# Two waits of a recurrence's state scan, listed in the other order

### Which function is being tuned?

```python
def cell(h, x):
    gi = x @ W_ih + b_ih
    gh = h @ W_hh + b_hh
    i_r, i_z, i_n = jnp.split(gi, 3, axis=-1)
    h_r, h_z, h_n = jnp.split(gh, 3, axis=-1)
    r = jax.nn.sigmoid(i_r + h_r)
    z = jax.nn.sigmoid(i_z + h_z)
    n = jnp.tanh(i_n + r * h_n)
    h_new = (1.0 - z) * n + z * h
    return (h_new, h_new)
...
x = x + attention(scan(cell, cond_2048, x), ...)
x = x + ffn(mix(x, ...), ...)
```

### Which lines change?

The wait for the tanh of z moves from ahead of the loop over the halves to behind the wait for the tanh of n, in the first half.

```diff
-                dve.wait_ge(z_gate, t + 1)
                 for half, chunks in enumerate(HALF_CHUNKS):
                     dve.wait_ge(n_gate, 2 * t + 1 + half)
+                    if half == 0:
+                        dve.wait_ge(z_gate, t + 1)
                     dve.tensor_tensor_scan(flat(h_parts[:, chunks]), flat(h_coef[:, chunks]),
                                            h_cells[:, H_CELLS * half:H_CELLS * half + H_CELLS], 0.0, ALU.mult, ALU.add
                                            ).then_inc(h_done, 1)
```

### What does the profiler show before the change?

One profiled execution on the slowest core, in us unless ns is written; L12 is line 12 of the kernel. 1 busy time (PEld: TensorE's weight loads), 2 busy tenths in 40 slices (PEclk: granted clock), 3 DMA queues, 4 the chain that ended last, 5 costly groups with the idle time before them and its releaser, 6 DMA issues. The chain is left out here.

```text
span 1526.5 us, 90666 instructions; the slowest of 8 cores (1523.2 to 1526.5 us)
## 1 busy us (share of the span) xinstructions
PE 1451.6 (95%) x38621; PEld 1105.4 (72%) x38621; DVE 1097.7 (72%) x6615; ACT 755.0 (49%) x4728; POOL 33.6 (2%) x63
## 2 busy tenths in 40 slices
PE   5999999999999999999999999999999999999988
PEld 5777776677678776777777776777777776777677
DVE  3666667877777777777777777777777767776643
ACT  4566666654445544444444444444444444544323
POOL 0010001000000000000000000000000000000000
PEclk9999999999999999999999999999999999999989
DMA  6223334431100001011001011011010000000400
GB/s 180 80 83 90 106 94 124 133 89 36 35 4 4 5 15 35 25 30 40 25 25 32 28 29 31 24 35 35 25 35 25 21 4 4 4 5 17 155 2 15
DMA packets 34294, 67.93 MB, mean 45 GB/s; under 512 B 5216, under 2 KB 17760, under 8 KB 33504
## 3 DMA queue, kind: packets, MB, share of 16 engines
q1 hardware_dynamic: 30048, 49.53, 11.1%
q0 software_dynamic: 3840, 12.59, 2.7%
HBM read 55.29 MB, written 6.82 MB: 41 GB/s over the span
## 5 line engine op out<-in xcount | busy, mean ns | idle before, releaser
L548 PEld LDWEIGHTS pair<-h_parts,late 128*128 128x128 f16 x8192 | 433.0, 95 | 116.9 <-issue 107.4
L548 PE MATMUL pair<-h_parts,late 128*128 128x2 f16 x8192 | 478.2, 165 | 0.9
L551 PE MATMUL pair<-h_parts,late 128*128 128x4 f16 x8192 | 471.7, 165 | 0.0
L551 PEld LDWEIGHTS pair<-h_parts,late 128*128 128x128 f16 x8192 | 438.5, 96 | 0.0
L926 ACT ACTIVATE n_coef<-pre 128x4 f32<-128x4 f32 x512 | 106.9, 209 | 523.7 <-DVE pre L1182 523.7
L532 PE MATMUL bank<-late,h_parts 128*2 128x256 f16 x8192 | 313.4, 272 | 43.9 <-DVE h_parts L1208 25.3
L539 PE MATMUL bank<-late,h_parts 128*2 128x256 f16 x8192 | 314.2, 273 | 0.1
L1188 DVE STREAM_TRANSPOSE turn<-bank 128x128 f32<-128x128 f32 x512 | 161.9, 316 | 178.9 <-PE bank L539 166.7
L532 PEld LDWEIGHTS bank<-late,h_parts 128*2 128x2 f16 x8192 | 148.5, 81 | 174.5 <-DVE h_parts L1208 148.7
L1208 DVE TENSOR_TENSOR_SCAN h_parts<-h_coef,pair 128x16 f16<-128x16 f32 x1024 | 138.6, 176 | 117.4 <-ACT pair L931 115.9
L539 PEld LDWEIGHTS bank<-late,h_parts 128*2 128x2 f16 x8192 | 167.2, 83 | 59.1 <-DVE h_parts L1214 2.8
(11 more groups left out here) (227 smaller groups left out, 1671.6 us busy)
## 6 DMA issues: line engine op xcount, KB each, us to landing
raw<-in_ffn POOLq DMA_DIRECT2D x48, 256.0 KB, 3.3
raw<-in_ffn SPq DMA_DIRECT2D x48, 256.0 KB, 3.4
late<-tern_scratch SPq DMA_DIRECT2D x3, 2048.0 KB, 16.2
fold_in<-in_fold SPq DMA_DIRECT2D x16, 320.0 KB, 3.1
fold_in<-in_fold SPq DMA_DIRECT2D x16, 256.0 KB, 2.8
wqk_mem<-in_w_hh SPq DMA_DIRECT2D x4, 768.0 KB, 13.6
tern_scratch<-abs_out SPq DMA_DIRECT2D x24, 128.0 KB, 2.3
tern_scratch<-tern_piece SPq DMA_DIRECT2D x24, 128.0 KB, 2.3
```

The lines of the kernel that those rows point to most:

```text
L548: pe.matmul(terms[:, 1:5:2], w_low[:, c, RZ + m * P:RZ + m * P + P], h_parts[:, c, 6:7].to_broadcast([P, 2]), start=(m % 2 == 0 and c == 0 ...
L551: mm = pe.matmul(terms[:, 1:5].rearrange("p (i s) -> p i s", i=2), w_high[:, c, RZ + m * P:RZ + m * P + P], h_parts[:, c, 4:6].unsqueeze(1 ...
```

### How long did it take before?

| what | value |
|---|---|
| time, median of 3 runs | 1539.24 us (1538.92 to 1541.72) |
| the profiled execution's own time | 1528.36 us |
| its span (slowest core; all cores) | 1526.5 us (1523.2 to 1526.5 us) |
| PE busy | 1451.6 us (95%) |
| PEld busy (weight loads, overlapping PE) | 1105.4 us (72%) |
| DVE busy | 1097.7 us (72%) |
| ACT busy | 755.0 us (49%) |
| granted TensorE clock, mean of the slowest core | 0.992 |

### Did it help?

New time over old: 0.9828, so faster.

The changed kernel takes 1513.18 us (median of 4 runs, 1511.46 to 1518.22), the kernel before 1540.48 us (4 runs, 1538.92 to 1541.97). The ratio is 0.9828, with a 95% interval of 0.9802 to 0.9855. That is 0.0172 x 1540.48 = 26.5 us, or 0.052 us for each of the 512 steps of the recurrence.

The account below looks back on a forecast made before the run. The prediction took the kernel as bound by the recurrence's 512 dependent steps, whose next products wait for the state scan. Saving 0.05 us in some 480 steps takes 24 us off 1539.24, so 1515 us, range 1504 to 1527.

Parts of the forecast that it names:

- The separate instruction holds the wait listed last: At the state scan: an instruction carries its first listed wait; a further one becomes a semaphore instruction of its own ahead.
- The hop falls from 0.11 us to that of a single wait, 0.03 us: From the end of the first tanh of n to the scan: up to 0.08 us saved a step.
- The wait for z limits the first scan's gain to 0.06 us: z ends at 800.96; with a 0.11 us hop the scan starts no earlier than 801.07, a gain of 0.06.
- The second half scan limits the step's gain to 0.04 to 0.06 us: The second tanh of n ends about 801.12, so the second scan moves from about 801.21 to 801.15 to 801.17.
- 0.05 us in some 480 of 512 steps, 24 us: Sum over the recurrence's steps: 24 us off 1539.24 us, with 0.29 us of waiting a step leaving room.
- The way to the other side: Issuing the separate z wait just before the scan costs 0.03 us more a step, near 1555 us; slower had chance 0.03.

### Why was the prediction right, and where steps of it missed?

The main cause: of the two waits of the first half scan, the one listed last stands in a semaphore instruction of its own ahead of it, 512 times in either trace. Before, that was the wait that ends last, for the tanh of n, and the first half scan of the state started 0.11 us after the tanh had ended; now that wait is carried by the scan, which starts 0.04 us after it. The next step's products follow the first half scan at the same distance as before (0.25 and 0.24 us from start to start), so the whole 0.07 us reaches a step in which they wait for it: the median step went from 2.622 to 2.557 us. In the trace of one core, 349 of 511 steps gained 0.062 us on average and the others nothing, 21.8 us in all. The kernel went from 1540.48 to 1513.18 us (ratio 0.9828, 0.9802 to 0.9855); against other runs of the kernel before, with a median of 1533.54 us, the gain is 20.4 us. With the same exchange made in the bad direction at another instruction of the changed kernel, the first transpose of a step, that transpose started 0.07 us later after its products, and the kernel took 1.0027 (1.0013 to 1.0042) of the time before: the gain was gone.

The forecast was 1515 us, within 1504 to 1527. Point by point:

- **The separate instruction holds the wait listed last.** Right. The trace shows 512 semaphore instructions of VectorE's sequencer, of 21 ns each, which wait for the tanh of n before and for the tanh of z after. That an instruction carries one wait holds for all 11,375 records of core 0 before that name a wait and are no semaphore instructions. That each further wait has an instruction of its own does not always hold: 66 of the 1800 semaphore instructions name two.
- **The hop falls from 0.11 us to that of a single wait, 0.03 us.** Right, but for a hundredth: it fell to 0.04 us in the step read, and in the median of all steps from 0.101 to 0.035 us. With a single wait and no separate instruction its mean was 0.033 us. Why a late wait costs 0.07 us more in an instruction of its own, the runs do not show.
- **The wait for z limits the first scan's gain to 0.06 us.** Missed, narrowly. The first scan gained 0.07 us in one step read closely and 0.065 us in the median of all steps. The prediction charged the early separate wait with the same 0.11 us hop as the late one. With both waits merged into one semaphore, so that no separate instruction is left, the scan started at the same 0.42 us behind the scan of the n sums, and the kernel took 0.9836 (0.9802 to 0.9871) of the time before, no different from 0.9828; it was 4.0 us quicker than the changed kernel, within the spread of the runs. A separate wait that is done before the carried one costs little here, 0.007 us in the mean hop.
- **The second half scan limits the step's gain to 0.04 to 0.06 us.** Missed. The second half scan gained 0.065 us as well, and only the rest behind the full scan gained less, 0.05 us in the same step. But the rest does not set the step: from the first half scan to the transpose behind the next products it was 1.34 us before and is 1.34 us after. The rest comes into play when it is later still. With the late wait of the second half scan alone moved into a separate instruction in the changed kernel, the rest started 0.07 us later, the loads of the second half of the products sat idle for 90.1 us where it had been 61.5, and the kernel took 0.9988 (0.9967 to 1.0009) of the time before.
- **0.05 us in some 480 of 512 steps, 24 us.** Both terms missed, and their errors cancel: a step that gained got about 0.062 us, and 349 of 511 did. The mean wait of 0.29 us a step hid the other 162, in which TensorE was busy with other products when the scan ended. So it is partly luck that the total fell within the 20 to 27 us measured.
- **The way to the other side**, that a separate wait just ahead of the scan costs 0.03 us more in each step, did not come: without any separate instruction the mean hop was 0.007 us shorter.

### What carries over to other kernels?

Where an instruction on the critical path has more than one wait, list first the one that ends last, and look in the trace at which wait has become an instruction of its own: here each such place in a chain of 512 steps was worth about 0.07 us in a step that waited there, some 19 to 27 us in all. Merging an early wait into the late one's semaphore gained at most a few us more than the right order did (4.0 us, within the spread of the runs), so here the order was nearly enough. Count the steps in which the next engine really waits, and do not take a mean wait for room in every step. And when a chain splits in two, look at both halves: an earlier first half brought little when the second came 0.07 us late.

### What did the runs show of the hardware that was not expected?

The separate semaphore instructions at the half scans and at the first transpose are each recorded with 21 ns in every run that has them, yet one cost about 0.07 us where its wait ended last, and 0.007 us on average where its wait ended first. Behind ScalarE it is 0.101 against 0.035 us of hop in the median, and behind TensorE 0.73 against 0.66 us from the products to the transpose in one step. The record of such an instruction says nothing of its price. Most of the 0.007 us is in six steps of 512, in which the hop to the scan was above 0.12 us and up to 0.39 us; with a single wait it stayed at 0.034 us or less on that core. What happens in those six steps is open.

The cores of one execution, which run the same program, differ, and in the changed kernel's profiled execution the spans mostly grow as the granted TensorE clock falls, from 1501.5 us at 0.994 to 1510.7 us at 0.987. These are three lines of its list of cores (span from first to last instruction, mean granted clock), the two ends and a core between them:

```profile
core 1: 1510.7 us, clock 0.987
core 2: 1501.5 us, clock 0.994
...
core 5: 1508.0 us, clock 0.987
```

The time is that of the slowest core, here 9.2 us above the quickest. The clock does not account for all of it, as core 5 at the same 0.987 was 2.7 us quicker than core 1. The run with the transpose's waits exchanged had a like spread, 1525.6 us at 0.993 to 1535.9 us at 0.986, and so had a run of the kernel before, 1521.6 us at 0.996 to 1534.6 us at 0.984, so the spread does not come from the shorter step. What lowers the clock of single cores was not tried.
